# Twelve places for activated up blocks, and the engines' order at the change of stage written out

### What does this kernel compute?

```python
# layer 1: state-space scan, GELU, LayerNorm, residual, LayerNorm
bu = einsum('bld,nd->lbn', u, B);  x_t = a * x_{t-1} + bu_t
y = xs @ C.T + u @ D.T
x = layernorm(u + layernorm(gelu(y)) * gamma + beta)
# layer 2: dense FFN plus product-key experts (64 x 64 = 4096 experts, 4 heads, top 8)
sim = q(x) . keys;  top-8 of 64 per side, then top-8 of the 64 sums, softmax
w = silu((x . down_embed[idx]) * softmax)        # done as a full masked 4096-wide product
experts = sum_k w * up_embed[idx]
dense = silu(x @ W_up.T) @ W_down.T
out = layernorm(x + dense + experts)
```

### What does the change do?

The buffer `hs` of eight adjacent blocks becomes twelve separate blocks of 1 KB a partition, used in turn through cycle 12 and the first eight from cycle 13 on. The orders of TensorE, ScalarE and VectorE from the last tiles of the first stage to the end of cycle 6 are written out, call by call; up to four up blocks of a cycle may now come before the outputs of the last cycle. From cycle 7 on the order is the one of before. ScalarE gets two waits before the first use of the four new places, VectorE one before a gate buffer is written again. The diff, cut:

```diff
-    hs = at(178, KC * CH, BF16)
+    hs = [at(kb, CH, BF16) for kb in (178, 179, 180, 181, 182, 183, 184, 185, 198, 199, 205, 206)]
+    def hs_block(n, i):
+        return hs[(8 * n + i) % 12] if n <= 12 else hs[i]
@@ def pe_out
-            t.matmul(bank[:], hs[:, ic * CH + tt * 128: ic * CH + (tt + 1) * 128],
+            t.matmul(bank[:], hs_block(n, ic)[:, tt * 128:(tt + 1) * 128],
@@ def tensor_all
-        for i in range(NT):
+        for i in range(15):
...
+        pe_y_half(t, 15, 0)
+        pe_y_half(t, 15, 1)
+        pe_tr(t, 12)
+        pe_sims(t, 11)
         pe_g(t, 0, 0)
-        pe_tr(t, NT - 3)
-        pe_sims(t, NT - 4)
+        pe_tr(t, 13)
+        pe_sims(t, 12)
+        pe_up(t, 0, 0)
         pe_g(t, 0, 1)
-        pe_tr(t, NT - 2)
-        pe_sims(t, NT - 3)
+        pe_tr(t, 14)
         pe_g(t, 0, 2)
-        pe_tr(t, NT - 1)
-        pe_sims(t, NT - 2)
+        pe_sims(t, 13)
+        pe_tr(t, 15)
+        pe_sims(t, 14)
+        pe_sims(t, 15)
         pe_g(t, 0, 3)
-        pe_up(t, 0, 0)
-        pe_sims(t, NT - 1)
-        for i in range(1, 8):
+        pe_up(t, 0, 1)
+        pe_up(t, 0, 2)
+        pe_g(t, 1, 0)
+        for i in range(3, 7):
             pe_up(t, 0, i)
-        pe_g(t, 1, 0)
         pe_g(t, 1, 1)
-        for tt in range(4):
-            if tt < 2:
-                pe_g(t, 1, 2 + tt)
-            pe_out(t, 0, 2 * tt)
-            pe_out(t, 0, 2 * tt + 1)
-        for i in range(8):
+        pe_g(t, 1, 2)
+        pe_up(t, 0, 7)
+        pe_up(t, 1, 0)
+        pe_up(t, 1, 1)
+        for k in range(0, 3):
+            pe_out(t, 0, k)
+        pe_up(t, 1, 2)
+        pe_up(t, 1, 3)
+        pe_out(t, 0, 3)
+        pe_g(t, 1, 3)
+        pe_out(t, 0, 4)
+        pe_out(t, 0, 5)
+        pe_g(t, 2, 0)
+        pe_g(t, 2, 1)
+        pe_out(t, 0, 6)
+        pe_out(t, 0, 7)
+        for i in range(4, 8):
             pe_up(t, 1, i)
+        pe_g(t, 2, 2)
+        pe_up(t, 2, 0)
+        pe_up(t, 2, 1)
+        pe_out(t, 1, 0)
+        pe_out(t, 1, 1)
+        pe_up(t, 2, 2)
+        pe_g(t, 2, 3)
+        pe_up(t, 2, 3)
+        for k in range(2, 5):
+            pe_out(t, 1, k)
+        pe_g(t, 3, 0)
...
@@ def act_h
         sc.wait_ge(s_up, n * 8 + i + 1)
-        sc.activation(hs[:, i * CH:(i + 1) * CH], up_bank(n * 8 + i)[:], AF.Silu).then_inc(s_h, 1)
+        if n == 1 and i == 0:
+            sc.wait_ge(s_c2, 3 * NT)
+        if n == 1 and i == 2:
+            sc.wait_ge(s_xyst[1], 16 * NT // 2)
+        sc.activation(hs_block(n, i), up_bank(n * 8 + i)[:], AF.Silu).then_inc(s_h, 1)
@@ def dve_select
         v.wait_ge(s_xy[q % 3], 16 * (q // 3 + 1))
+        if q >= 2:
+            v.wait_ge(s_stok, q - 1)
@@ def vector_all
-        dve_gates(v, 0, 2, 0, (0, 1))
-        dve_gates(v, 0, 3, 0, (2, 3))
-        dve_gates(v, 1, 0, 0, (4, 5))
...
+        dve_select(v, 0, 2)
+        dve_first(v, 0, 2)
+        dve_sum(v, 1)
+        dve_second(v, 0, 2)
+        dve_acc(v, 0, 0)
+        dve_arg(v, 0, 2)
+        dve_select(v, 0, 3)
+        dve_first(v, 0, 3)
+        dve_sum(v, 2)
+        dve_second(v, 0, 3)
+        dve_acc(v, 0, 1)
+        dve_arg(v, 0, 3)
...
-        for n in range(3, NCY):
+        for n in range(7, NCY):
```

More of the change, by code:

```diff
@@ L639, in tensor_all @@
-        for n in range(2, NCY):
+        pe_g(t, 1, 2)
[15 more added lines that the diff above has]
+        for i in range(4, 8):
+            pe_up(t, 1, i)
+        pe_g(t, 2, 2)
@@ new lines, in tensor_all @@
+        pe_up(t, 2, 0)
[8 more added lines that the diff above has]
+        pe_g(t, 3, 0)
+        pe_g(t, 3, 1)
+        for k in range(5, 8):
+            pe_out(t, 1, k)
+        pe_up(t, 2, 4)
+        pe_up(t, 2, 5)
+        pe_g(t, 3, 2)
+        pe_up(t, 2, 6)
+        pe_up(t, 2, 7)
+        pe_up(t, 3, 0)
+        pe_out(t, 2, 0)
@@ new lines, in tensor_all @@
+        pe_up(t, 3, 1)
+        pe_out(t, 2, 1)
+        pe_out(t, 2, 2)
+        pe_up(t, 3, 2)
+        pe_g(t, 3, 3)
+        pe_out(t, 2, 3)
+        pe_up(t, 3, 3)
+        for k in range(4, 8):
+            pe_out(t, 2, k)
+        for i in range(4, 8):
+            pe_up(t, 3, i)
+        pe_g(t, 4, 0)
+        pe_g(t, 4, 1)
+        pe_out(t, 3, 0)
+        pe_g(t, 4, 2)
+        pe_up(t, 4, 0)
+        pe_up(t, 4, 1)
+        pe_out(t, 3, 1)
+        pe_out(t, 3, 2)
+        pe_g(t, 4, 3)
@@ new lines, in tensor_all @@
+        pe_up(t, 4, 2)
+        pe_up(t, 4, 3)
+        for k in range(3, 6):
+            pe_out(t, 3, k)
+        pe_g(t, 5, 0)
+        pe_out(t, 3, 6)
+        pe_out(t, 3, 7)
+        for i in range(4, 8):
+            pe_up(t, 4, i)
+        for tt in range(1, 4):
+            pe_g(t, 5, tt)
+        pe_up(t, 5, 0)
+        pe_up(t, 5, 1)
+        for k in range(0, 4):
+            pe_out(t, 4, k)
+        pe_up(t, 5, 2)
+        pe_g(t, 6, 0)
+        pe_out(t, 4, 4)
+        pe_g(t, 6, 1)
@@ L640, in tensor_all @@
+        pe_out(t, 4, 5)
+        pe_out(t, 4, 6)
+        pe_up(t, 5, 3)
+        pe_out(t, 4, 7)
+        for i in range(4, 8):
+            pe_up(t, 5, i)
+        pe_g(t, 6, 2)
+        pe_out(t, 5, 0)
+        pe_out(t, 5, 1)
+        pe_g(t, 6, 3)
+        for k in range(2, 8):
+            pe_out(t, 5, k)
+        for i in range(0, 8):
+            pe_up(t, 6, i)
+        for n in range(7, NCY):
             for tt in range(4):
@@ L746, in scalar_all @@
         sc.activation(spa[:], spa[:], AF.Ln).then_inc(s_softplus, 1)
-        for i in range(NT):
+        for i in range(9):
             if i >= 5:
@@ L760, in scalar_all @@
                 act_stat(sc, i - 1)
+        act_exp(sc, 4)
+        act_gelu(sc, 9)
+        act_trev(sc, 6)
+        act_norm(sc, 7)
+        act_exp(sc, 5)
+        act_stat(sc, 8)
+        act_trev(sc, 7)
+        act_gelu(sc, 10)
+        act_norm(sc, 8)
+        act_exp(sc, 6)
+        act_stat(sc, 9)
+        act_gelu(sc, 11)
+        act_norm(sc, 9)
+        act_stat(sc, 10)
+        act_trev(sc, 8)
+        act_exp(sc, 7)
+        act_gelu(sc, 12)
+        act_norm(sc, 10)
+        act_stat(sc, 11)
@@ L761, in scalar_all @@
+        act_trev(sc, 9)
+        act_exp(sc, 8)
+        act_gelu(sc, 13)
+        act_norm(sc, 11)
+        act_trev(sc, 10)
+        act_stat(sc, 12)
+        act_exp(sc, 9)
+        act_gelu(sc, 14)
+        act_trev(sc, 11)
+        act_norm(sc, 12)
+        act_stat(sc, 13)
+        act_exp(sc, 10)
+        act_gelu(sc, 15)
+        act_norm(sc, 13)
+        act_trev(sc, 12)
+        act_stat(sc, 14)
+        act_trev(sc, 13)
         act_gev(sc, 0, 0)
-        act_exp(sc, NT - 5)
-        act_norm(sc, NT - 2)
@@ L764, in scalar_all @@
-        act_trev(sc, NT - 3)
+        act_exp(sc, 11)
+        act_norm(sc, 14)
+        act_stat(sc, 15)
         act_gev(sc, 0, 1)
-        act_stat(sc, NT - 1)
-        act_exp(sc, NT - 4)
-        act_trev(sc, NT - 2)
+        act_norm(sc, 15)
+        act_trev(sc, 14)
+        act_exp(sc, 12)
+        act_trev(sc, 15)
         act_gev(sc, 0, 2)
-        act_norm(sc, NT - 1)
-        act_exp(sc, NT - 3)
+        act_exp(sc, 13)
         act_gev(sc, 0, 3)
-        act_trev(sc, NT - 1)
         sc.wait_ge(s_sims, NT)
-        act_h(sc, 0, 0)
@@ L777, in scalar_all @@
-        act_exp(sc, NT - 2)
-        act_h(sc, 0, 1)
+        act_x1(sc, 0)
+        for i in range(0, 3):
+            act_h(sc, 0, i)
+        act_x1(sc, 1)
+        act_exp(sc, 14)
+        act_h(sc, 0, 3)
+        act_gev(sc, 1, 0)
+        act_h(sc, 0, 4)
         act_silu(sc, 0)
-        for i in range(2, 6):
-            act_h(sc, 0, i)
-        act_exp(sc, NT - 1)
+        act_h(sc, 0, 5)
+        act_gev(sc, 1, 1)
+        act_exp(sc, 15)
         act_h(sc, 0, 6)
         act_h(sc, 0, 7)
-        act_x1(sc, 0)
@@ L786, in scalar_all @@
-        act_gev(sc, 1, 0)
-        act_gev(sc, 1, 1)
         act_silu(sc, 1)
-        act_x1(sc, 1)
+        act_x1(sc, 2)
         act_gev(sc, 1, 2)
+        act_h(sc, 1, 0)
+        act_h(sc, 1, 1)
         act_silu(sc, 2)
-        act_x1(sc, 2)
+        act_silu(sc, 3)
         act_gev(sc, 1, 3)
[L794 to L800, removed]
@@ L801, in scalar_all @@
-        act_silu(sc, 5)
         act_gev(sc, 2, 0)
         act_gev(sc, 2, 1)
+        act_h(sc, 1, 2)
+        act_silu(sc, 4)
+        act_x1(sc, 3)
+        act_x1(sc, 4)
+        act_h(sc, 1, 3)
+        for i in range(5, 8):
+            act_x1(sc, i)
+        act_h(sc, 1, 4)
+        act_h(sc, 1, 5)
+        act_silu(sc, 5)
+        act_x1(sc, 8)
+        act_x1(sc, 9)
+        act_h(sc, 1, 6)
         act_gev(sc, 2, 2)
+        act_h(sc, 1, 7)
+        act_h(sc, 2, 0)
         act_silu(sc, 6)
+        act_silu(sc, 7)
@@ L806, in scalar_all @@
         act_gev(sc, 2, 3)
-        act_silu(sc, 7)
+        act_gev(sc, 3, 0)
+        for i in range(10, 13):
+            act_x1(sc, i)
+        act_h(sc, 2, 1)
         act_silu(sc, 8)
-        for i in range(8):
-            act_h(sc, 2, i)
[L811 to L814, removed]
```

(298 more changed lines are left out.)

### What does the profiler show before the change?

The page is one execution under the profiler, slowest core; times in us unless marked ns, Lnnn a source line. Parts: engine busy times, 40 slices in busy tenths (PEclk is TensorE's granted clock), DMA queues, the critical chain, the costliest instruction groups (busy, mean ns, idle before and its releaser), DMA issues.

```text
span 1219.6 us, 16268 instructions; the slowest of 8 cores (1214.2 to 1219.6 us)
## 1 busy us (share of the span) xinstructions
PE 1162.6 (95%) x5440; PEld 524.5 (43%) x5440; DVE 998.1 (82%) x1033; ACT 589.9 (48%) x632; POOL 235.5 (19%) x348
## 2 busy tenths in 40 slices
PE   4999999997888999799999999999999999999997
PEld 1444444443333444344444444444444444444443
DVE  2775688989897999979798797979797887979774
ACT  0003577796745373634353624344343535667571
POOL 5002423364000001111000101200001110637350
PEclk9999999998998999999999999999999999999999
DMA  9998322287721218369431357862126587133123
GB/s 152 174 186 149 88 74 100 70 206 177 154 75 29 78 44 143 59 123 163 83 87 27 80 102 138 117 136 70 41 78 104 105 135 149 52 96 95 44 87 112
DMA packets 117728, 127.58 MB, mean 105 GB/s; under 512 B 73104, under 2 KB 73232, under 8 KB 116496
## 3 DMA queue, kind: packets, MB, share of 16 engines
q0 software_dynamic: 23472, 54.18, 26.5%
q1 hardware_dynamic: 94032, 71.86, 23.7%
q10 hardware_dynamic: 144, 0.52, 0.2%
HBM read 141.90 MB, written 16.78 MB: 130 GB/s over the span
## 4 chain that ended last, share of the span: by engine, by line
PE 84%; DVE 6%; issue 4%; DMA 2%; ACT 2%; POOL 1%; DVEq 0%; ACTq 0%; POOLq 0%; SPq 0%
PE ps L548 17%; PE ps L564 17%; PE ps L587 16%; PE ps L583 16%; PE ps L462 7%; PE ps L491 3%; PE ps L484 3%; PE ps L430 2%; DMA arena<-bmt 1%; PE ps L532 1%; DVE arena L987 1%; DVE arena L979 1%; DMA arena<-u_tok 1%; ACT arena L717 1%; DVE arena L963 1%
## 5 line engine op out<-in xcount | busy, mean ns | idle before, releaser
L717 ACT ACTIVATE arena<-arena 128x4096 bf16<-128x4096 bf16 x64 | 231.3, 3614 | 266.4 <-DVE arena L987 266.4
L587 PE MATMUL ps<-arena 128*128 128x512 bf16 x1024 | 243.6, 381 | 4.5 <-DMA arena<-arena 4.5
L583 PE MATMUL ps<-arena 128*128 128x512 bf16 x1024 | 242.5, 380 | 0.9 <-ACT arena L721 0.9
L548 PE MATMUL ps<-arena 128*128 128x512 bf16 x1024 | 230.9, 384 | 8.7 <-ACT arena L713 8.4
L564 PE MATMUL ps<-arena 128*128 128x512 bf16 x1024 | 226.9, 382 | 9.3 <-ACT arena L721 9.3
L1014 DVE TENSOR_TENSOR arena<-arena,ps 128x512 f32<-128x512 f32 x128 | 87.4, 683 | 91.3 <-PE ps L587 91.1
L548 PEld LDWEIGHTS ps<-arena 128*128 128x128 bf16 x1024 | 100.4, 99 | 136.9 <-issue 22.8
L564 PEld LDWEIGHTS ps<-arena 128*128 128x128 bf16 x1024 | 100.5, 98 | 132.5 <-issue 13.6
L587 PEld LDWEIGHTS ps<-arena 128*128 128x128 bf16 x1024 | 100.5, 98 | 126.4 <-issue 6.6
L583 PEld LDWEIGHTS ps<-arena 128*128 128x128 bf16 x1024 | 100.4, 98 | 122.8 <-issue 2.8
L972 DVE TENSOR_TENSOR arena<-arena 128x4096 bf16<-128x4096 bf16 x64 | 146.5, 2288 | 4.6 <-DVE arena L963 0.9
(11 more groups left out here) (95 smaller groups left out, 891.0 us busy)
## 6 DMA issues: line engine op xcount, KB each, us to landing
arena<-x1t_h SPq DMA_DIRECT2D x16, 1024.0 KB, 6.8
arena<-xy_h SPq DMA_DIRECT2D x64, 256.0 KB, 2.8
arena<-det POOLq DMA_DIRECT2D x32, 256.0 KB, 12.7
arena<-u_tok SPq DMA_DIRECT2D x16, 512.0 KB, 3.9
arena<-wupt POOLq DMA_DIRECT2D x32, 256.0 KB, 13.2
arena<-wdnt POOLq DMA_DIRECT2D x32, 256.0 KB, 9.8
arena<-uem POOLq DMA_DIRECT2D x32, 256.0 KB, 14.5
out<-arena POOLq DMA_DIRECT2D x10, 512.0 KB, 3.0
```

The source lines that it names most:

```text
L548: m = t.matmul(ps[h][:], x1T[n % 2][:, tt * D + kc * 128: tt * D + (kc + 1) * 128], half(wg, h)[:, kc * 512:(kc + 1) * 512], start=(kc == ...
L583: t.matmul(bank[:], hs[:, ic * CH + tt * 128: ic * CH + (tt + 1) * 128], half(wd, h)[:, ic * 512:(ic + 1) * 512], start=(ic == 0), stop=False)
L587: m = t.matmul(bank[:], sT[(4 * n + tt) % 6][:, ec * 128:(ec + 1) * 128], half(we, h)[:, ec * 512:(ec + 1) * 512], start=False, stop=(ec = ...
L717: sc.activation(mw[q % 2], mw[q % 2], AF.Silu, scale=1.0 / XS).then_inc(s_silu, 1)
```

### How fast was the old version?

| what | before |
|---|---|
| median of 3 runs | 1221.99 us (1221.36 to 1223.44) |
| the profiled execution's own time | 1221.46 us |
| span in the profile, slowest core | 1219.6 us (all cores 1214.2 to 1219.6) |
| TensorE matmul busy | 1162.6 us, 95% |
| VectorE busy | 998.1 us, 82% |
| ScalarE busy | 589.9 us, 48% |
| GpSimd busy | 235.5 us, 19% |
| one of the four long gate passes on VectorE (L963, L972, L979, L987) | 2283 to 2288 ns |
| first pass of `dve_sum` (L992) | 1218 ns |
| load of a chunk's transposed x, issue to landing (16 of 1024 KB) | 6.8 us |

### What happened to the run time?

New time over old: 0.978, so faster.

The changed kernel takes 1193.8 us (median of 4 runs, 1193.0 to 1197.3) against 1221.8 us before: ratio 0.978, 95% interval 0.9765 to 0.9792, so 28 us faster. The profiled executions agree: the eight cores' spans average 1216.8 us before (1214.2 to 1219.6) and 1187.9 us after (1184.5 to 1191.9).

What follows compares the result with a forecast made beforehand. TensorE was taken to bound the kernel, busy 1162.6 of 1219.6 us. From 1222 us, 18 for stops and 5 for the clock go and 3 for new stops come: 1202 us, 1187 to 1219 in 8 of 10.

Steps and rivals of the forecast that it cites:

- TensorE is the bound, and only its stops between 200 and 560 us can be saved: Whole kernel: TensorE busy 1162.6 of 1219.6 us, full behind 560 us; it stands still 30.6 us between 200 and 560.
- 18 us of the stops go, 3 us of new ones come, net 15: TensorE, 200 to 560 us: 18 of 30.6 us idle go; 3 us come at g(2,0) and g(3,0).
- 5 us come back from the clock: TensorE, 200 to 560 us: the clock of 0.96 cost 13 us; with fewer stops 5 us come back.
- 76 us of matmuls instead of 62 ahead of the seventh output cover VectorE's lag: TensorE ahead of out(0,6): twelve up-block places allow about 76 us of matmuls, 62 before, covering most of VectorE's lag.
- VectorE loses 15.9 us to SiLUs that come late: VectorE, 200 to 560 us: it loses 15.9 us to late SiLUs and is busy 315.9 of 360 us.
- The strongest way to slower, orders that miss the real durations, 1234 us: Three early cycles: fixed orders add a stop of some 4 us each, old stops kept, 1234 us; chance of slower 0.11.

### Why was the prediction right or wrong?

The forecast was 1202 us (1187 to 1219), faster; the kernel took 1193.8 us, against 1221.8 us before. The direction and the range held, and the gain was 28 us where 20 were forecast.

**What caused the outcome.** TensorE no longer stands still while VectorE catches up, because up to four up blocks of a cycle are done ahead of the last cycle's outputs and the lists of all three engines are written for it. With those blocks put back behind the outputs and all else as changed the kernel took 1210.9 us: 17 of the 28 us. Two blocks instead of four gave 1201.8 us. What that edit loses includes what its own place for ScalarE's activations costs; the best orders without blocks ahead were not run. The rest, some 11 us, comes from the new orders without blocks ahead; with the new order of the first stage's last tiles alone the kernel took 1218.0 us (4 us), and on top of the rest that part is worth 8 us (1201.8 us without it).

**Step: TensorE is the bound, and only its stops between 200 and 560 us can be saved.** Right. On core 2 its idle time there fell from 30.6 to 13.0 us, over all eight cores from 32.1 to 12.7 us, and behind 560 us it was full in both kernels.

**Step: 18 us of the stops go, 3 us of new ones come, net 15.** Right in size: net 17.6 us on core 2, and 30.6 to 14.9 us, 15.7, from the slowest core of before to that of after. Between these two cores 21 us of old stops went (the 9.3 and 8.0 us behind ScalarE's evictions, and 3.7 of the 8.7 us ahead of the transposes) and 5.3 us came, so both parts were larger than forecast and nearly cancelled. And the place of the new stops was wrong. The prediction put them at the first `pe_g` of cycles 2 and 3, behind the load of the transposed x; that cost 0.9 us on core 2 and nothing on the slowest core. The stops for transposed gates were 1.7 us at the first output of cycle 0 and 5.7 us at the seventh of cycle 2, instead of one of 4.5 us, and a new one of 2.4 us stood ahead of cycle 4's first up block, for the up weights of the second range. What the forecast priced at nothing is the transposition of the gates under load: the one behind the 5.7 us was used 16.3 us after its issue, beside 2 MB of weight loads, where the median of all is 3.1 us to landing.

**Step: 5 us come back from the clock.** This is the term that was mis-sized. The granted clock rose from 0.96 to 0.99 between 200 and 560 us on core 2, 13.2 us lost before and 3.5 after, so about 10 us came back. By the mean clock of all eight cores, 0.987 to 0.994 over the whole span, it was 8 us. No row gave the 5 of 13 us. The stops that went lay in stretches in which the clock had fallen: on core 2, from 350 to 400 and from 500 to 550 us, TensorE stood still 7.0 and 8.3 us at a clock of 0.90 and 0.93 before, and 1.1 and 0.2 us at 1.00 after. From 450 to 500 us, where its new stops lie, the clock fell from 1.00 to 0.93. The Trainium skill, page "TensorE: Matmul & The Clock Gate", section "Part 1: The HAM clock gate (the "warmup" mystery)", says that this gate has two states, half rate and full rate; the traces agree, as eight matmuls take 1.73 us in full flow and 3.4 us, about twice that, right after a stop of 5.7 us.

**Step: 76 us of matmuls instead of 62 ahead of the seventh output cover VectorE's lag.** Right that the amount counts (none, two and four up blocks ahead in each early cycle: 1210.9, 1201.8, 1193.8 us), incomplete in how. I took it for a lag that is covered once and then shrinks. With the blocks ahead in cycle 1 alone the kernel took 1207.0 us, only 4 us better than with none. What the sum lacked is a circle, which the trace of the kernel without blocks ahead shows: outputs wait for transposed gates, so the up blocks behind them are late; ScalarE's list stands at those up blocks with the next SiLU behind them; VectorE waits for that SiLU, and its gates are late again. The first leg starts in both kernels from a slow transposition, used 12.4 us after its issue without blocks ahead and 16.3 us after it with them. Without blocks ahead VectorE stood still 28.5 us behind SiLUs between 300 and 650 us, with them 14.9 us. The changed kernel has the circle too, at the same output, but there VectorE loses 6.4 us by it and not 11.5. The Trainium skill, page "TensorE: Matmul & The Clock Gate", section "Architectural detail: the array is 16× 32×32, not 1× 128×128", calls ScalarE and VectorE "strict FIFO"; the trace agrees: without blocks ahead ScalarE waited 16.5 us for an up block, and the SiLU that VectorE wanted came only after five activations.

**Step: VectorE loses 15.9 us to SiLUs that come late.** Read rightly, but this is not where the gain came: between 300 and 650 us they were 15.9 us before and 14.9 after. VectorE gained instead at its accumulations, which the prediction doesn't name: they waited 22.7 us for outputs before and 4.5 after in the same stretch.

**The strongest way to slower, orders that miss the real durations, 1234 us.** It didn't happen to the change. That orders which miss the durations can cost more than these 12 us was shown by another kernel: the old one with four up blocks ahead of all eight outputs in cycles 2 to 6, and VectorE's list untouched, took 1264.2 us, 42 us slower than the 1221.8 us of before. VectorE waited 47.8 us (22.7 before) at accumulations that stood ahead of gates it could have made. Four blocks a cycle, spread among the outputs and with matched lists, are worth 17 us.

### What carries over to other kernels?

When one engine lags at a change of stage, work put ahead on the bound engine pays only if the in-order lists of its partners are moved with it: here four up blocks a cycle were worth 17 us with matched lists, while four put ahead in the old lists cost 42 us. Look for circles, a wait on the bound engine that holds back the work another engine needs to end that wait; one cycle's cushion didn't end it here, as up blocks ahead in cycle 1 alone brought 4 of the 17 us. Parts of such a change don't add up: the new order of the first stage's last tiles brought 4 us alone and 8 us on top of the rest, since a stop ahead of a bottleneck costs little until the bottleneck is gone.

### What did the runs show of the hardware?

The clock made up a larger part than expected: 17.6 us less standing still on TensorE came with about 10 us less lost to the lower clock on the same core (19 and 8 us in the mean of all eight). After the stop of 5.7 us in the changed kernel eight matmuls of 128x512 take about twice their usual time, and then the usual one again; a stop of 2.45 us was followed by 16 matmuls in 5.30 us, which take 3.6 us in full flow, and one of 1.73 us by eight at their usual time:

```profile
328.06 1.89 PE L592 MATMUL ps<-arena 128*128 128x512 bf16 x8 [1.73 <-DMA arena<-arena]
...
472.06 3.42 PE L592 MATMUL ps<-arena 128*128 128x512 bf16 x8 [5.71 <-DMA arena<-arena]
475.32 1.89 PE L588 MATMUL ps<-arena 128*128 128x512 bf16 x8
...
496.04 3.62 PE L553 MATMUL ps<-arena 128*128 128x512 bf16 x16
502.10 5.30 PE L569 MATMUL ps<-arena 128*128 128x512 bf16 x16 [2.45 <-DMA arena<-wupt]
```

(1.89 us includes the overlap with the next group, which starts 1.73 us later.)

The transposing DMA of a tile of gates landed 3.0 to 17.3 us after its issue on this core, at a median of 3.1 us; the fourteen that took over 9 us were all issued within 16 us behind the issue of weight loads of 2 MB (at 453, 486, 525, 542, 670, 712, 740, 754 us and later). That the loads are the cause is not shown by a run.
